# A product of zeros after each group of gathered rows, in the bank where the gathered sums are added up

## The chip, the cores and the metric

The kernel runs on one core of one Trainium2 chip. A core has a matrix engine (TensorE: PE for its products, PEld for its weight loads), VectorE (DVE), ScalarE (ACT), GpSimd (POOL) and an engine that issues transfers (SP). Each works through its own list of instructions in the order written, and they meet only at semaphores. The metric is the device time of one execution in microseconds (us).

## The reference, cut to what matters

Two layers run over x of 4 batches of 1024 tokens with 128 channels, with a layer norm after each of their parts:

```
x = layernorm(x + L0_attn(x))      # linear-attention part, 8 heads
x = layernorm(x + L0_ffn(x))       # two inner layers of windowed attention and a gated feed-forward
x = layernorm(x + L1_attn(x))      # samples 33 neighbouring rows for each token, weights and adds them
x = layernorm(x + L1_ffn(x))       # 8 experts
```

The change lies in the third line. For each token, 33 positions pos are worked out; the rows of x at floor(pos) and at the next one are fetched, weighted by head, and added:

```
g = g_lo + frac * (g_hi - g_lo)                # rows gathered at lo and hi
out_h = einsum('blshd,blhs->blhd', g, w)       # a sum over the 33 samples s
out = silu(out_h @ out_w.T)
```

## The kernel before, in words

The first two lines of the reference ("first") are done batch by batch. The third ("second") of batch b is done while the first two of batch b + 1 run: the function `run` goes once through `first` for batch 0, then in a loop of three iterations through a merged list of `first(b)` and `second(b - 1)`, and at the end (the tail) through `second` of the last batch merged with the experts. The merged order of each engine is written out ahead, from due times (`AT`, `both_steps`, `tail_steps`), and is the same in every iteration of the loop.

In `second`, the 33 samples of one tile of 128 tokens are taken in groups of three (SC = 3), so 11 groups a tile and 88 a batch (CHUNKS); half a batch (four tiles, 44 groups, BCH) shares one bank of PSUM, c0, key `("sum", j)`. A group goes through four stages:

- GpSimd issues three indirect DMAs (`gather`, L656), each of 128 rows of 256 values, into one of five buffers (GB = 5, `gat`). Before it fills a buffer anew it waits until the group that used it five groups ago has been added (`chunk_added`, semaphore `c_acc`).
- VectorE multiplies the three rows by their weights in place (step "g", L1113, semaphore `c_prod`).
- TensorE adds them (step "acc"): it waits for `c_prod`, then turns the six 128x128 halves over by a product with the identity, in f32, all into the same 128 columns of c0 (L1459). The sixth raises `c_acc`, the last of a half raises the bank's own semaphore.
- After 44 groups ScalarE copies the bank out (step "cT"), TensorE multiplies by the output weights (step "co", L1468).

Two lists share TensorE: the "acc" steps stand between steps of `first` such as the projections (L1355), the scores (L1427, L1434), the turned tiles (L1238), the spread reciprocals (L1376) and the attention products (L1389), and in the tail between steps of the experts (L1522, L1524, L1527, L1531).

A product of zeros is no new form here: in step "heads" the line L1306, `mm(att[:, j, :], identb[:], ap3(none[:], [[0, BLK]]), start=True, ...)`, multiplies the bf16 identity by a column of bf16 zeros read 512 times, to open a bank; the mask of the scores at L1427 is added by a product of the same shape and type.

Of the kernel before, what the change touches and what calls it, by code (L numbers as in the profile page):

```python
# [17 lines left out]
BLK = 512  # L18
# [36 lines left out]
def ap3(tensor_ap, dims):  # L55

    return bass.AP(tensor=tensor_ap.tensor, offset=tensor_ap.offset, ap=[tensor_ap.ap[0]] + [list(d) for d in dims])
# [211 lines left out]
def build(nc, A):  # L269
# [6 lines left out]
    with ExitStack() as ctx:  # L276
        def sb(name, shape, dt=F32):
            return ctx.enter_context(nc.sbuf_tensor(name, shape, dt))
# [18 lines left out]
        none = sb("none", [P, 1], BF16)  # L297
        cols = sb("cols", [P, 64])
        ident = sb("ident", [P, P])
        identb = sb("identb", [P, P], BF16)  # L300
# [154 lines left out]
        def reach(eng, sem, value):  # L455

            if not isinstance(value, int) or value > 0:
                eng.wait_ge(sem, value)
                if not isinstance(value, int) and eng in (nc.gpsimd, nc.sync):
                    apart(eng)  # L460

        def apart(eng):

            eng.nop(nofuse=True)

        def wait(eng, name, b, n):

            reach(eng, SEM[name], (b + (name in AHEAD)) * PER[name] + n)
# [6 lines left out]
        def wait_drained(eng, key, b):  # L475

            bank, n = where[key]
            reach(eng, drained[bank], (b + (bank in CB)) * turns[bank] + n + 1)

        def wait_free(eng, key, b):  # L480

            bank, n = where[key]
            reach(eng, drained[bank], (b + (bank in CB)) * turns[bank] + n)
            return psum[bank]

        def full(key):
            return filled[where[key][0]]
# [739 lines left out]
        def _(pe):  # L1227
# [5 lines left out]
            mm = PE.matmul  # L1233

            def turn_tiles(out, src, n=TB):

                for i in range(n):
                    ins = PE.transpose(out[:, P * i:P * (i + 1)], src(i), ident[:])  # L1238
                return ins
# [198 lines left out]
            def second(b, what, *a):  # L1438
                if what == "x2t":
                    j, = a  # L1440
                    wait(pe, "ln_out", b, 7 + j)
                    out = wait_free(pe, ("x2t", j), b)
                    turn_tiles(out, lambda i: x2[:, BLK * j + P * i:BLK * j + P * (i + 1)]).then_inc(full(("x2t", j)), 1)
                elif what == "wk":
                    t, = a
                    out = wait_free(pe, ("wk", t), b)
                    mm(out[:, 0:CW], x2[:, P * t:P * (t + 1)], wc[:], start=True, stop=True).then_inc(full(("wk", t)), 1)
                elif what == "acc":

                    n, = a  # L1450
                    j, i = divmod(n, BCH)
                    if i == 0:
                        wait_free(pe, ("sum", j), b)
                    out = psum[where[("sum", j)][0]]
                    wait(pe, "c_prod", b, n + 1)
                    c = P * (i // NCH)
                    parts = [gat[:, n % GB, s, D * h:D * (h + 1)] for s in range(SC) for h in range(2)]
                    for k, x in enumerate(parts):
                        ins = mm(out[:, c:c + P], x, ident[:], start=(i == 0 and k == 0),  # L1459
                                 stop=(i == BCH - 1 and k == len(parts) - 1), is_transpose=True, skip_group_check=True)  # L1460
                    ins.then_inc(SEM["c_acc"] if i < BCH - 1 else full(("sum", j)), 1)
                elif what == "co":
                    j, = a
                    wait_drained(pe, ("sum", j), b)
                    apart(pe)
                    out = wait_free(pe, ("co", j), b)
                    for i in range(TB):
                        ins = mm(out[:, P * i:P * (i + 1)], cT[:, P * i:P * (i + 1)], ow2[:], start=True, stop=True)  # L1468
                    ins.then_inc(full(("co", j)), 1)
# [36 lines left out]
            def expert(what, q):  # L1506
# [25 lines left out]
                ins.then_inc(moe_full(what, q), 1)  # L1532

            run(pe, first, second, moe)
            moe_drained(pe, "vs", QA - 1)
            for m in range(B):
# [130 lines left out]
```

## Time and profile before

| | us |
|---|---|
| median of 3 runs | 2609.62 |
| lowest, highest | 2607.42, 2620.22 |
| the profiled execution | 2605.33 |
| its span, first to last instruction | 2603.5 |

The profile is of one execution. Busy time is what an engine's instructions took; idle time before a group is given with what ended it ("releaser"). The chain is the work that ended last, followed back from the last instruction. The granted clock of TensorE stands as a share of full speed: 1.00 is 2.4 GHz and 0.50 is 1.2 GHz, and a value between is a mean over a stretch that had both. Batch 0's `first` runs alone to about 430 us, the loop from there to about 2030 us, and the tail after it; groups of gathered rows are added from 472 to 2449 us.

### The profile page before, as it was taken

How to read it: one execution, taken by the hardware profiler on the slowest of the kernel's cores; microseconds unless marked ns; L12 is line 12 of the kernel's file. 1: busy time of each engine (PE TensorE's matmuls, PEld its weight loads, DVE VectorE, ACT ScalarE, POOL GpSimd, SP SyncE). 2: the span in 40 equal slices, each digit the busy share in tenths (PEclk: the TensorE clock that was granted, in tenths of full speed). 3: DMA queues.
4: the chain of work that ended last, by engine and by line, in shares of the span. 5: the costliest groups of instructions: out<-in, count | busy, mean ns of one | idle time of the engine just before them, and what ended most of it. 6: DMA issues, size and time to landing. Idle time of an engine off the chain costs nothing.

```text
span 2603.5 us, 35069 instructions
## 1 busy us (share of the span) xinstructions
PE 1791.6 (69%) x12489; PEld 1160.7 (45%) x12489; DVE 1312.8 (50%) x2221; ACT 1082.2 (42%) x2403; POOL 1149.4 (44%) x1136
## 2 busy tenths in 40 slices
PE   2577867458777665577786755766885377777895
PEld 1344534345445433354454333544552155555564
DVE  3675735456576334665664346646652333332225
ACT  3265653345554343355444434544543222222342
POOL 0000000766566505765566137745662367777300
PEclk9898988778898877789888877888997577778796
DMA  3010000333223312332233223322331422333202
GB/s 104 5 26 13 17 17 17 91 97 90 73 85 90 77 34 63 97 96 76 80 92 88 46 41 97 99 74 78 89 91 43 109 87 87 90 92 92 68 1 57
DMA packets 95402, 180.15 MB, mean 69 GB/s; under 512 B 21352, under 2 KB 52208, under 8 KB 94960
## 3 DMA queue, kind: packets, MB, share of 16 engines
q0 software_dynamic: 50688, 138.48, 19.5%
q1 hardware_dynamic: 44528, 39.27, 5.5%
q8 instruction: 107, 1.75, 0.3%
q14 instruction: 79, 0.65, 0.1%
HBM read 152.50 MB, written 8.39 MB: 62 GB/s over the span
## 4 chain that ended last, share of the span: by engine, by line
PE 34%; DVE 19%; issue 17%; ACT 10%; POOL 10%; another core or an unknown queue 8%; DMA 1%; SPq 1%; DVEq 0%; POOLq 0%; ACTq 0%
POOL pool_c L656 9%; PE c L1459 4%; PE pb L1355 3%; DVE pool_c L1113 3%; PE pa L1355 3%; DVE ssq L1018 2%; ACT prob L786 2%; PE tb L1238 2%; PE ta L1238 2%; PE ta L1376 2%; PE pb L1416 1%; PE pa L1397 1%; PE tb L1389 1%; PE pb L1407 1%
## 5 line engine op out<-in xcount | busy, mean ns | idle before, releaser
L656 POOL DMA_INDIRECT pool_c<-rows_of_x,idx x1056 | 1089.9, 1032 | 861.7 <-issue 282.9
L1113 DVE TENSOR_TENSOR pool_c<-pool_c 128x768 f32<-128x768 f32 x352 | 339.4, 975 | 219.7 <-DMA pool_c<-rows_of_x,idx 157.2
L1459 PE MATMUL c<-ident,pool_c 128*128 128x128 f32 x2112 | 352.8, 309 | 111.3 <-DVE pool_c L1113 79.7
L1459 PEld LDWEIGHTS c<-ident,pool_c 128*128 128x128 f32 x2112 | 289.1, 162 | 235.9 <-issue 158.2
L705 ACT COPY pool_a<-ta 128x512 f32<-128x512 f32 x200 | 117.8, 589 | 294.8 <-remote 115.2
L648 POOL MEMSET pool_a<- 128x2048 f32 x4 | 7.2, 1806 | 428.9 <-PE pa L1407 428.8
L786 ACT ACTIVATE prob<-sc,nmax 128x128 f32<-128x128 f32 x512 | 180.4, 383 | 32.7 <-DVE nmax L1028 19.4
L1355 PE MATMUL pa<-wqkv,pool_a 128*128 128x512 f32 x192 | 121.8, 721 | 58.4 <-DVE pool_a L1071 45.5
L1355 PE MATMUL pb<-wqkv,pool_a 128*128 128x512 f32 x192 | 118.8, 704 | 51.0 <-DVE pool_a L1071 27.8
L1028 DVE TENSOR_REDUCE nmax<-sc 128x8 f32<-128x1024 f32 x64 | 77.5, 1210 | 141.0 <-remote 134.6
L1018 DVE TENSOR_REDUCE ssq<-pool_a 128x16 f32<-128x1024 f32 x64 | 77.9, 1218 | 108.8 <-ACT pool_a L762 99.1
L1376 PE MATMUL ta<-ident,rinv 128*64 128x128 f32 x1024 | 85.7, 296 | 62.6 <-DVE rinv L1033 38.1
L786 ACT ACTIVATION_READ_ACCUMULATOR prob<-sc,nmax 128x1 f32 x512 | 113.7, 222 | 0.0
L861 ACT ACTIVATE prob<-prob 128x512 f32<-128x512 f32 x64 | 40.3, 630 | 166.8 <-DVE prob L1151 129.9
L1376 PEld LDWEIGHTS ta<-ident,rinv 128*64 128x64 f32 x1024 | 62.5, 145 | 81.7 <-issue 66.9
L1389 PE MATMUL tb<-pool_a,vring 128*64 128x64 f32 x1024 | 84.3, 246 | 20.9 <-issue 20.8
L1389 PE MATMUL tb<-pool_a,vmix 128*64 128x64 f32 x1024 | 85.4, 248 | 18.7 <-issue 18.7
L744 ACT ACTIVATE lnq<-lnc 128x512 f32<-128x512 f32 x32 | 20.1, 628 | 175.8 <-DVE lnc L996 115.8
L1407 PE MATMUL pb<-pool_a,w 128*128 128x512 f32 (+1 forms) x96 | 63.7, 752 | 38.0 <-ACT pool_a L754 19.9
L1041 DVE TENSOR_TENSOR pool_a<-tb,pool_a 128x512 f32<-128x512 f32 x64 | 43.9, 686 | 89.2 <-remote 56.0
L1088 DVE TENSOR_TENSOR pool_a<-pool_a 128x1024 f32<-128x1024 f32 x64 | 78.4, 1225 | 19.8 <-remote 11.7
L1080 DVE TENSOR_TENSOR pool_a<-pool_a,rot 128x512 f32<-128x512 f32 x128 | 85.2, 706 | 0.1
(353 smaller groups left out, 3632.8 us busy)
## 6 DMA issues: line engine op xcount, KB each, us to landing
pool_c<-rows_of_x,idx POOLq DMA_INDIRECT x1056
vmix<-vring SPq DMA_DIRECT2D x128, 128.0 KB
rows_of_x<-x2tok SPq DMA_DIRECT2D x8, 512.0 KB
xtok<-in_x SPq DMA_DIRECT2D x4, 512.0 KB, 5.3
x_of_all<-x2tok SPq DMA_DIRECT2D x4, 512.0 KB, 3.4
x2tok<-x_of_all SPq DMA_DIRECT2D x8, 256.0 KB, 3.1
out<-pool_a SPq DMA_DIRECT2D x8, 256.0 KB, 2.4
wqkv<-in_wqkv SPq DMA_DIRECT2D x1, 1536.0 KB
```

The source lines that it names most:

```text
L656: pool.indirect_dma_start(gat[:, n % GB, s, :], None, table, bass.IndirectOffsetOnAxis(ap=idx[:, t, SC * c + s:SC * c + s + 1], axis=0),). ...
L705: nc.scalar.copy(dst, src[:, :] if view is None else view(src)).then_inc(empty(key), 1)
L786: ins = nc.scalar.activation(prob[:, n % 2, pr, e, :], sc[:, e, P * pr:P * (pr + 1)], ACT.Exp, bias=nmax[:, n % 2, e, pr:pr + 1], accum_ou ...
L1018: V.tensor_reduce(ssq[:, t % 2, 0, :], sq[:, :, :].rearrange("p w (h d) -> p (w h) d", h=HB), AXX, ALU.add).then_inc(SEM["b_ss"], 1)
L1080: V.tensor_tensor(r2[:, :, :, at:at + 32], qn[:, :, :, o:o + 32], ap3(rot[:, l, t, 1, 0, at:], [[DH, 2], [0, HB], [1, 32]]), ALU.mult).the ...
L1113: V.tensor_tensor(g4, g4, wv, ALU.mult).then_inc(SEM["c_prod"], 1)
L1238: ins = PE.transpose(out[:, P * i:P * (i + 1)], src(i), ident[:])
L1355: mm(out[:, :], hT[:, P * n:P * (n + 1)], wqkv[:, l, c:c + INNER], start=True, stop=True).then_inc(full(key), 1)
L1376: ins = mm(out[DH * e:DH * (e + 1), c:c + P], ap3(rinv[:, n % 2, h:h + 1], [[0, DH]]), ident[:], start=True, stop=True, skip_group_check=True)
L1389: ins = mm(out[DH * e:DH * (e + 1), P * pr + HALF * half:P * pr + HALF * (half + 1)], v[:, 2 * pr + e, :], PT[:, n % 2, pr, e, q], start=T ...
L1407: mm(out[0:w, :], w1[:, l, c:c + w], hn[:, :], start=True, stop=True).then_inc(full(key), 1)
L1459: ins = mm(out[:, c:c + P], x, ident[:], start=(i == 0 and k == 0), stop=(i == BCH - 1 and k == len(parts) - 1), is_transpose=True, skip_g ...
```

## The change

Ahead of the wait of each "acc" step but the first of a half, TensorE is given one more product: the bf16 identity (128x128) times the zero column read 512 times, added (start=False) into all 512 columns of the same bank c0. It adds zero to what lies there. It has no wait and raises no semaphore. The first group of each half (i == 0) gets none, so there are 43 x 2 x 4 = 344 of them.

```
--- before.py
+++ after.py
@@ -1452,6 +1452,9 @@
                     if i == 0:
                         wait_free(pe, ("sum", j), b)
                     out = psum[where[("sum", j)][0]]
+                    if i:
+                        for _ in range(1):
+                            mm(out[:, :], identb[:], ap3(none[:], [[0, BLK]]), start=False, stop=False, skip_group_check=True)
                     wait(pe, "c_prod", b, n + 1)
                     c = P * (i // NCH)
                     parts = [gat[:, n % GB, s, D * h:D * (h + 1)] for s in range(SC) for h in range(2)]
```

## Rows read from the trace of the kernel before

**Rows 1.** The page, part 1: busy us (share of the span) and instructions.

```profile
PE 1791.6 (69%) x12489; PEld 1160.7 (45%) x12489; DVE 1312.8 (50%) x2221; ACT 1082.2 (42%) x2403; POOL 1149.4 (44%) x1136
```

**Rows 2.** The page, part 4: the chain that ended last, by engine, by line.

```profile
PE 34%; DVE 19%; issue 17%; ACT 10%; POOL 10%; another core or an unknown queue 8%; DMA 1%; SPq 1%; DVEq 0%; POOLq 0%; ACTq 0%
```

**Rows 3.** Windows: us, each engine's busy time (instructions), PEclk, DMA share, GB/s.

```profile
100.00:430.00 330.00, 243.08 (x1942) 141.42 (x1942) 185.25 (x311) 186.06 (x492) 1.80 (x1) 0.91 0.08 19
430.00:475.00 45.00, 20.74 (x275) 13.34 (x276) 20.96 (x43) 10.00 (x11) 16.53 (x17) 0.68 0.27 42
2030.00:2450.00 420.00, 289.74 (x1375) 205.60 (x1374) 138.37 (x229) 99.60 (x152) 274.85 (x280) 0.75 0.32 86
475.00:2450.00 1975.00, 1365.61 (x9254) 892.56 (x9252) 999.79 (x1584) 798.87 (x1756) 1126.47 (x1105) 0.82 0.30 81
```

**Rows 4.** The chain between 475 and 2450 us, by line.

```profile
by line: issue 20.5%; POOL pool_c L656 12.4%; another core or an unknown queue 10.8%; PE c L1459 4.8%; DVE pool_c L1113 3.5%; PE pb L1355 2.8%; PE pa L1355 2.5%; PE tb L1238 1.8%; DVE ssq L1018 1.8%; PE ta L1238 1.7%; PE ta L1376 1.6%; PE p
```

**Rows 5.** Groups by line, 475 to 2450 us: busy us, mean ns, idle before, releasers.

```profile
L656 POOL DMA_INDIRECT pool_c<-rows_of_x,idx x1041 | 1074.9, 1033 | 792.8 <-issue 278.7 <-PE c L1459 218.5 <-DVE idx L1181 212.0
L1459 PE MATMUL c<-ident,pool_c 128*128 128x128 f32 x2100 | 350.0, 309 | 98.6 <-DVE pool_c L1113 67.0 <-issue 31.0
```

**Rows 6.** Who waited for whom, 475 to 2450 us: total us, times, longest.

```profile
POOL pool_c L656 <- PE c L1459: 218.5, 88, 11.3
...
DVE pool_c L1113 <- DMA pool_c<-rows_of_x,idx: 157.2, 67, 5.2
...
PE c L1459 <- DVE pool_c L1113: 67.0, 19, 18.1
```

**Rows 7.** Line L1459, its durations: ns least/median/most, first and last start.

```profile
L1459 PE MATMUL c<-ident,pool_c x2112: 269/273/477, 471.9 to 2448.8; 128*128 128x128 f32 x192
```

**Rows 8.** Timeline of TensorE: start us, us, line, count; half and full clock.

```profile
438.03 0.63 PE L1306 MATMUL sc<-none,identb 128*128 128x512 bf16 x1
438.59 0.70 PE L1311 MATMUL sc<-pool_a 128*64 128x128 f32 x4
...
445.66 0.39 PE L1306 MATMUL sc<-none,identb 128*128 128x512 bf16 x1
445.98 0.44 PE L1311 MATMUL sc<-pool_a 128*64 128x128 f32 x4
...
596.42 0.59 PE L1427 MATMUL sc<-band,identb 128*128 128x512 bf16 x2
```

**Rows 9.** Line L1427, its durations: ns least/median/most, first and last start.

```profile
L1427 PE MATMUL sc<-band,identb x128: 379/379/634, 125.8 to 1937.9; 128*128 128x512 bf16 x128
```

**Rows 10.** Timeline of TensorE around two groups of gathered rows.

```profile
570.65 0.42 PE L1459 MATMUL c<-ident,pool_c 128*128 128x128 f32 x1
...
571.72 0.89 PE L1238 MATMUL tb<-ident,pool_a 128*128 128x128 f32 x4
572.44 0.82 PE L1459 MATMUL c<-ident,pool_c 128*128 128x128 f32 x6
573.10 0.60 PE L1238 MATMUL ta<-ident,prob 128*128 128x128 f32 x4
573.53 0.60 PE L1238 MATMUL tb<-ident,prob 128*128 128x128 f32 x4
573.97 0.82 PE L1459 MATMUL c<-ident,pool_c 128*128 128x128 f32 x6
574.63 1.02 PE L1355 MATMUL pb<-wqkv,pool_a 128*128 128x512 f32 x2
```

**Rows 11.** Windows of a stretch of turned tiles alone, and after it.

```profile
401.70:405.00 3.30, 3.30 (x16) 3.03 (x15) 0.69 (x1) 2.52 (x5) 0.00 (x0) 0.50 0.01 2
405.10:408.00 2.90, 2.47 (x9) 1.07 (x7) 0.00 (x0) 2.48 (x4) 0.00 (x0) 1.00 0.29 85
```

**Rows 12.** Timeline of TensorE in the first of these windows.

```profile
401.95 1.06 PE L1238 MATMUL c<-ident,xm 128*128 128x128 f32 x4
...
404.51 0.86 PE L1238 MATMUL c<-ident,xm 128*128 128x128 f32 x4
```

More of the change, by code:

```diff
@@ L1454, in second @@
                     out = psum[where[("sum", j)][0]]
+                    if i:
+                        for _ in range(1):
+                            mm(out[:, :], identb[:], ap3(none[:], [[0, BLK]]), start=False, stop=False, skip_group_check=True)
                     wait(pe, "c_prod", b, n + 1)
```

## The prediction, made blind

> **What bounds the kernel now.** I read the busy times first: no engine is full, TensorE has the most at 69% of the span, VectorE 50% [rows 1]. So the end is set by waits between engines, and the next view is the chain: 34% of it runs on TensorE, 19% on VectorE, 10% on GpSimd, 17% is issue and 8% has no owner [rows 2]. The windows then say where: between 475 and 2450 us, 1975 of 2604 us, the gathered rows are added; TensorE is busy 1366 of these 1975 us (69%) and idle for 609, its mean granted clock is 0.82 [rows 3]. In this stretch the adding line L1459 makes up 4.8% of the chain, the gathers L656 12.4% [rows 4]. L1459 is busy for 350 us there, the largest group on TensorE, and TensorE waits for VectorE's product of gathered rows only 19 times (67 us); the other way round GpSimd waits 88 times (218.5 us) for a group to be added before it may gather again, and VectorE 67 times (157.2 us) for a gather to land [rows 5, 6]. The reader is to see a ring (gather, weight, add, gather) that shares TensorE with another list of steps, in which now the one and now the other is late.
>
> **The change, part by part.** Nothing is removed, no wait added, no transfer moved. 344 products are added (43 x 2 halves x 4 batches), all on TensorE, each with one weight load.
>
> *Price of one.* The same product stands at L1306: from its start to the next start 0.56 us at half clock (438.03 to 438.59) and 0.32 us at full clock (445.66 to 445.98), but the next one there is of another tile, 128*64 [rows 8]. Two of the same shape in a row (L1427) take 0.59 us together, at full clock, and one lasts 379 ns from start to recorded end [rows 8, 9]: the second starts 0.59 - 0.38 = 0.21 us after the first. At half clock I double this to 0.43. So one costs between 0.21 and 0.32 us at full clock, 0.43 and 0.56 at half. I take the low pair (0.216 and 0.43), because what follows at L1459 is a full 128*128 tile, as at L1427. How many run at which clock: one product of L1459 lasts 0.42 us at half clock [rows 10] and 273 ns at full (the median) [rows 7]; the mean of 309 ns [rows 5] puts (309 - 273) / (420 - 273) = 24% at half clock. Mean price 0.76 x 0.216 + 0.24 x 0.43 = 0.267 us, 344 x 0.267 = 92 us of TensorE's time. By the dear pair 0.76 x 0.32 + 0.24 x 0.56 = 0.378 us, 130 us.
>
> *Where it lies.* The product has no wait, so it runs as soon as the step before it is done. Where the group would have waited for its rows anyway (19 waits of 350 groups [rows 6]) it costs nothing. Otherwise the group follows at once on a step of the other list: the groups at 572.44 and 573.97 stand back to back with turned tiles and a projection [rows 10]. There the group, and all that follows it in TensorE's list, starts 0.216 us later, until TensorE next waits for something else. Queued behind it are the six products of the group, then the next step of the other list; for these wait GpSimd (the buffer), ScalarE and VectorE (the turned tiles, the projections). So of 92 us the part counts that lies on the chain. The group that it stands in front of is the best measure: L1459 takes 4.8% of 1975 us = 95 us of the chain, out of 350 us busy [rows 4, 5], that is 27%. 0.27 x 92 = 25 us. Bounds: 0 (all in TensorE's 609 idle us) and 92 to 130 (all on the path).
>
> *What the clock gives back.* More work on TensorE can lift its granted clock where it stands at half, and then everything on TensorE runs faster there. From the stretch with the least of both to the long one: busy 46%, clock 0.68 (430 to 475 us) against 69% and 0.82 [rows 3], 0.14 for 0.23. The products add 92 / 1975 = 4.7% of busy time, which at this slope would be 0.028; but only the 24% that run at half clock can lift anything, so 0.007. TensorE's part of the chain in the stretch is about 0.34 x 1975 = 671 us [rows 2]; a clock of 0.827 for 0.82 shortens it by 671 x 0.007 / 0.827 = 6 us. That the two go together at all is not safe: in the tail (2030 to 2450) TensorE is busy 69% as well and the clock is only 0.75, and batch 0's stretch has 74% and 0.91 [rows 3], so the busy share alone does not set it. Bounds: nothing, and the 0.91 of batch 0's stretch, 671 x (1 - 0.82 / 0.91) = 66 us.
>
> *A rule weighed.* Four turned-tile steps, 16 f32 transposes and nothing else, ran from 401.95 to 405.2 us at a clock of 0.50, and the next stretch stood at 1.00 [rows 11, 12]: here transposes by themselves are followed by the full clock. The Trainium skill, in "TensorE: Matmul & The Clock Gate", Part 4 (PE-mode transpose), has it that work in transpose mode does not count as busy for the clock. By this rule the gathered groups would leave the clock low and the added product would be the only thing in them that lifts it, so the give-back would go toward its upper bound (some 2564 us in all); by the row they count already, and the product adds 0.216 us to a group of 6 x 0.11 = 0.65 us that is busy anyhow. I go by the row.
>
> *Sum.* 25 - 6 = +19 us, against the profiled execution's own 2605.3 us: 2624 us. That execution lies 4.3 us under the median of the runs shown (2609.6); on the median the sum is 2629. I predict 2627.
>
> **The rivals.**
>
> *The clock wins (faster).* If the product fills the holes that let the clock fall while TensorE waits, the whole stretch goes toward the 0.91 that batch 0 has. Then 25 us are paid and 66 given back: 2605 + 25 - 66 = 2564 us, and halfway there 2584. It decides from a clock of about 0.852 on, where 671 x (1 - 0.82 / 0.852) = 25 us. For it: a quarter of the groups run at half clock [rows 5, 7, 10], and the product stands just ahead of a wait. Against: it is short (0.216 us at full clock), it comes right after other work and not in the middle of the long waits, of which one lasts 18.1 us [rows 6], and the groups behind it are already work that is followed by the full clock [rows 11].
>
> *Hidden (no change).* If the part on the chain is not the 27% of L1459 but near nothing, because the steps after a group mostly wait for ScalarE or VectorE, the 609 idle us of TensorE [rows 3] swallow the 92: some 8 us paid, 6 given back, 2607 us (2612 on the median). For it: TensorE is idle for 31% of the stretch. Against: the idle time stands in few long pieces, and a group is seldom next to one [rows 6, 10].
>
> *The ring pays (clearly slower).* GpSimd waits 88 times for an added group [rows 6]. If the ring sets the pace and the other list is then late behind it, half of the products or more come onto the path at the dear price: 0.5 x 130 = 65, less 6 given back: 2664 us; all of them: 2605 + 130 = 2735 us. For it: the gathers are the largest line of the chain, 12.4% [rows 4]. Against: five buffers let the ring run ahead, and L1459's own part is 27%.
>
> **How the numbers follow.** The forecast (20 to 40% of the products' time on the path, a small give-back; 2615 to 2645 us) gets 0.54, the ring 0.12, hidden 0.22, the clock 0.12. A measurement of this kernel can tell about 0.5% from no change, 13 us around 2609.6. Of the forecast some 0.06 lies under 2622.7. So slower 0.54 - 0.06 + 0.12 = 0.60, same 0.22 + 0.06 = 0.28, faster 0.12. The range 2596 to 2664 takes in the forecast, all of hidden and the ring up to half of the products; outside are most of the clock's 0.12 and the far part of the ring.
>
> **What would show it.** The price: 344 bf16 products more at the new line, 0.21 us after each other's neighbour at full clock. The path: TensorE's busy time in the gather stretch up by about 92 us, and L1459 with the new line together at 5 to 7% of the chain there. The clock: 0.82 to 0.83 in that stretch; 0.85 or more speaks for the first rival. GpSimd's waits for L1459: near 218 us and 88 times if the ring is not the bound, well above if it is. The prediction is wrong if the time does not rise although the clock stays (the part on the path is mis-sized), or if the clock rises by more than 0.03.

## The result, and the profile after

The kernel with the added products takes 2644.62 us (median of 12 runs) against 2616.56 us (12 runs) of the kernel before on the same chip: ratio 1.0108, 95% interval 1.0079 to 1.0137, some 28 us slower. The forecast was 2627 us, +19 on the profiled execution. Its profiled execution took 2637.8 us.

In the lines of after, L1457 is the added product, and L1462 is the adding line that was L1459 before. In TensorE's list the added product stands directly ahead of its group's wait; steps of the other list can stand between it and the group before. So the "after" of the title is not directly after: that place is one of the experiments.

The busy times and the chain by engine, from the page of after (to be set against [rows 1, 2]):

```profile
PE 1841.5 (70%) x12833; PEld 1169.3 (44%) x12833; DVE 1303.1 (49%) x2221; ACT 1082.9 (41%) x2403; POOL 1135.1 (43%) x1136
...
PE 34%; DVE 18%; issue 15%; ACT 10%; another core or an unknown queue 10%; POOL 10%; DMA 2%; SPq 1%; DVEq 0%; POOLq 0%; ACTq 0%
```

There are 344 products more, and TensorE is busy for 50 us more, not for the 92 that the prediction gave as a sign: the rest of its work has become shorter, as the clock stands higher (the adding line, below, is an example). The windows of after, as in [rows 3] (us, busy time of each engine with its instructions, then PEclk, DMA share, GB/s):

```profile
100.00:430.00 330.00, 239.80 (x1942) 138.72 (x1942) 188.48 (x319) 185.71 (x492) 1.80 (x1) 0.92 0.08 19
475.00:2480.00 2005.00, 1412.76 (x9577) 900.50 (x9576) 987.71 (x1581) 798.32 (x1755) 1108.98 (x1103) 0.83 0.29 80
2040.00:2480.00 440.00, 305.36 (x1480) 208.57 (x1481) 140.82 (x235) 102.51 (x158) 272.18 (x280) 0.76 0.33 90
```

The first line is batch 0's stretch, where no product was added: it has nearly the same clock and busy time as before (0.92 and 240 us against 0.91 and 243). The window of the gathers is taken 30 us longer (2005 against 1975), because the last product of L1462 starts at 2480.3 us where that of L1459 started at 2448.8 [rows 7]. Its granted clock is 0.83 where it was 0.82 [rows 3]; TensorE's busy share in it went from 69% to 70%.

The new line's durations and the timeline around one of its products (as [rows 7, 10]):

```profile
L1457 PE MATMUL c<-none,identb x344: 376/379/634, 469.2 to 2476.3; 128*128 128x512 bf16 x172
```

```profile
569.33 0.60 PE L1238 MATMUL tb<-ident,prob 128*128 128x128 f32 x4
569.77 0.38 PE L1457 MATMUL c<-none,identb 128*128 128x512 bf16 x1
569.98 0.82 PE L1462 MATMUL c<-ident,pool_c 128*128 128x128 f32 x6
570.64 1.02 PE L1355 MATMUL pb<-wqkv,pool_a 128*128 128x512 f32 x2
```

The reader is to see that it starts where the four turned tiles before it end (569.33 + 4 x 0.11) and that the group follows 0.21 us later. Over all 344, the median from its start to the group's start is 216 ns at full clock and 427 ns at half; 281 run at full clock, 63 at half, which makes 87.6 us of TensorE's time.

The groups and the waits of the stretch, as in [rows 5, 6]:

```profile
L656 POOL DMA_INDIRECT pool_c<-rows_of_x,idx x1039 | 1058.3, 1019 | 840.2 <-PE c L1462 277.1 <-issue 267.0 <-DVE idx L1181 213.7
L1462 PE MATMUL c<-ident,pool_c 128*128 128x128 f32 x2092 | 339.5, 300 | 111.0 <-DVE pool_c L1113 61.1 <-issue 46.4 <-ACT pool_a L853 1.5
L1457 PE MATMUL c<-none,identb 128*128 128x512 bf16 x342 | 144.5, 423 | 10.1 <-issue 10.1
```

```profile
POOL pool_c L656 <- PE c L1462: 277.1, 122, 11.4
...
DVE pool_c L1113 <- DMA pool_c<-rows_of_x,idx: 143.8, 68, 5.2
...
PE c L1462 <- DVE pool_c L1113: 61.1, 18, 18.1
...
PEld c L1462 <- DVE pool_c L1113: 59.6, 34, 12.9
```

One product of the adding line takes 300 ns in the mean where it took 309: fewer of them meet half clock. TensorE's wait for the weighted rows has hardly changed (18 times for 19), so the new product hides behind it no more often than its few cases allow. Such a wait can also be recorded at the group's weight load, 34 times here; before it was this line, which [rows 6] leave out:

```profile
PEld c L1459 <- DVE pool_c L1113: 63.5, 31, 12.9
```

Most of the waits at products are waits at weight loads too. Counted once each over the whole trace, 33 of the 352 groups waited for rows before and 37 after, more than the prediction's 19 of 350, but still about one in ten. GpSimd waits for an added group 122 times for 88.

### The profile page after: what moved, and what is told of

Read it like the earlier page. It is cut to its first block, busy times and chain, and to the rows that moved or that the text cites. A ratio compares the mean times of both kernels' runs of the same rounds, so it can differ in the third digit from the quotient of the medians.

```text
span 2635.9 us, 35757 instructions
## 1 busy us (share of the span) xinstructions
PE 1841.5 (70%) x12833; PEld 1169.3 (44%) x12833; DVE 1303.1 (49%) x2221; ACT 1082.9 (41%) x2403; POOL 1135.1 (43%) x1136
## 4 chain that ended last, share of the span: by engine, by line
PE 34%; DVE 18%; issue 15%; ACT 10%; another core or an unknown queue 10%; POOL 10%; DMA 2%; SPq 1%; DVEq 0%; POOLq 0%; ACTq 0%
POOL pool_c L656 9%; PE c L1462 4%; DVE pool_c L1113 3%; PE pb L1355 3%; PE pa L1355 2%; DVE ssq L1018 2%; ACT prob L786 2%; PE tb L1238 2%; PE ta L1238 2%; PE pa L1397 2%; PE pb L1416 2%; DVE pool_a L1071 1%; DMA pool_c<-rows_of_x,idx 1%; PE c L1457 1%
## 5 line engine op out<-in xcount | busy, mean ns | idle before, releaser
L656 POOL DMA_INDIRECT pool_c<-rows_of_x,idx x1056 | 1075.6, 1019 | 909.7 <-DVE idx L1181 278.4
L1462 PE MATMUL c<-ident,pool_c 128*128 128x128 f32 x2112 | 343.8, 301 | 123.7 <-DVE pool_c L1113 73.8
L1462 PEld LDWEIGHTS c<-ident,pool_c 128*128 128x128 f32 x2112 | 286.7, 156 | 241.1 <-issue 147.6
L1457 PE MATMUL c<-none,identb 128*128 128x512 bf16 x344 | 145.6, 423 | 10.1 <-issue 10.1
L1434 PE MATMUL sc<-keyT,pool_a 64*64 64x128 f32 x2048 | 80.7, 277 | 17.3 <-issue 17.3
L1041 DVE TENSOR_TENSOR pool_a<-tb,pool_a 128x512 f32<-128x512 f32 x64 | 43.9, 686 | 88.9 <-remote 66.8
L1389 PE MATMUL tb<-pool_a,vmix 128*64 128x64 f32 x1024 | 78.5, 241 | 13.2 <-issue 12.9
L1407 PE MATMUL pa<-pool_a,w 128*128 128x512 f32 (+1 forms) x96 | 63.3, 747 | 33.2 <-ACT pool_a L754 25.8
```

The lines of the kernel that those rows point to most:

```text
L656: pool.indirect_dma_start(gat[:, n % GB, s, :], None, table, bass.IndirectOffsetOnAxis(ap=idx[:, t, SC * c + s:SC * c + s + 1], axis=0),). ...
L1407: mm(out[0:w, :], w1[:, l, c:c + w], hn[:, :], start=True, stop=True).then_inc(full(key), 1)
L1434: ins = mm(out[HALF * half:HALF * (half + 1), e, P * pr:P * (pr + 1)], qTs[rows, t % 2, pr, HALF * half:HALF * (half + 1)], keys, start=Fa ...
L1457: mm(out[:, :], identb[:], ap3(none[:], [[0, BLK]]), start=False, stop=False, skip_group_check=True)
```

## The experiments

Each kernel was timed against the kernel before on the same chip; only ratios are compared, as chips differ (before took 2612.9, 2644.9 and 2615.7 us on the three used here, four kernels on each, in the order in which they stand below). Edits are shown against the changed kernel. "Clock" is the granted clock, mean over all runs of the kernel, against that of the kernel before on the same chip.

What a higher clock is worth is needed to read them. Over the runs of the kernel before alone, time falls with the run's clock by 0.9, 1.0 and 1.2 us for each 0.001 on the three chips (correlation -0.4 to -0.5, so this is loose). TensorE's 34% of the chain [rows 2] gives nearly the same: 0.34 x 2603.5 / 0.83 = 1.07 us for each 0.001. I use 1.0. What a kernel would have lost at an unchanged clock, its gross cost, is then its loss plus 1.0 us for each 0.001 of clock that it gained. This sum is worked out, not measured.

**Two products in place of one.**

```diff
-                        for _ in range(1):
+                        for _ in range(2):
```

> Two products of zeros ahead of each group instead of one (688 in all). Theory 1 (array time on the path): the first added 88 us of TensorE's time and 28 us to the median, about a third of it; the second runs in the same place, so it costs about as much again, a little less if the clock rises further: +45 to +60 us against the kernel before, ratio 1.017 to 1.023, clock 0.84 to 0.86. Rival (the clock pays back): the second product lifts the clock more than it costs and the time is at or under that of one product, ratio 1.011 or less. Rival (hidden by waits): the first only took up waits, then the second adds more than the first: ratio 1.025 or more.

Measured: 1.0212 (1.0183 to 1.0241), 55 us; clock 0.848 against 0.824. The second product costs about as much as the first, and the clock rises again, by some 0.009. Gross 55 + 24 = 79 us of some 175 us of products. The chain of waits of this kernel between 475 and 2460 us, by line, says the same in another way, beside that of a second profile of the changed kernel (run "again", below):

```profile
by line: issue 18.2%; another core or an unknown queue 10.6%; POOL pool_c L656 7.0%; PE c L1462 6.3%; PE c L1457 4.0%; DVE pool_c L1113 3.0%; PE pb L1355 2.7%; PE pa L1355 2.5%; PE tb L1238 1.9%; PE pa L1397 1.8%; DVE ssq L1018 1.7%; PE ta 
```

```profile
by line: issue 18.1%; POOL pool_c L656 13.4%; another core or an unknown queue 11.1%; PE c L1462 4.9%; DVE pool_c L1113 3.4%; PE pa L1355 2.6%; PE pb L1355 2.3%; PE tb L1238 1.9%; PE c L1457 1.7%; DMA pool_c<-rows_of_x,idx 1.5%; PE ta L1238
```

L1457 has 4.0% of 1985 us = 79 us with two products and 1.7% = 34 us with one. (The page of the first profile of after has it at 1% of the span, rounded, 13 to 40 us.) So 39 to 45% of the products' own time lies on the chain in these two profiles, and it is the new line itself that stands there.

**A product of 64 columns.** The same count of instructions and weight loads.

```diff
-                            mm(out[:, :], identb[:], ap3(none[:], [[0, BLK]]), start=False, ...
+                            mm(out[:, 0:64], identb[:], ap3(none[:], [[0, 64]]), start=False, ...
```

> The same 344 products, each 64 columns wide instead of 512: the instructions, their weight loads and their places stay, an eighth of the array time is left. Theory 1 (array time on the path): a product of 64 columns takes some 0.03 to 0.06 us, 10 to 20 us in all, a third of it on the path: +3 to +7 us, ratio 1.001 to 1.003. Rival 2 (the extra pair of instructions and the weight load of 98 ns are what costs): the whole +28 us stays, ratio 1.008 to 1.013. The clock should stay at 0.83.

Measured: 1.0045 (1.0016 to 1.0073), 12 us; clock 0.828, +0.004. More than half of the cost is gone with the columns. But the step from its start to the group's is now 28 ns at full and 72 ns at half clock, some 12.5 us for all, and the gross cost of 12 + 4 us is no less than that. It was repeated (last but one run).

**The product in the tail alone**, 86 of 344.

```diff
-                    if i:
+                    if i and isinstance(b, int):
```

> The product only for the last batch's groups, in the tail: 86 of the 344. If all products cost alike: a quarter of 28 us, +7 us, ratio 1.003. By the two traces, where the delay against the kernel before is 30 us by the end of the loop and 32 us at the end, the tail's products cost 0 to +4 us, ratio 1.000 to 1.0015, and the loop's carry the rest. If the tail were where the clock pays (it stands lowest there, 0.75): faster, ratio 0.998 or less.

Measured: 1.002 (0.9999 to 1.004), 5 us; clock +0.005. A quarter of the products, by its interval 0 to 10 us: whether the tail is dearer or cheaper than the loop, where a quarter of 28 us would be 7, can't be told from it.

**Products of zeros beside a wait instead.** None at the groups; four at the head of each feed-forward pair, into its own bank, ahead of the wait for the normalised block.

```diff
                     if f == 0:
+                        out = wait_free(pe, ("gate", l, j, f), b)
+                        for _ in range(4):
+                            mm(out[:, :], identb[:], ap3(none[:], [[0, BLK]]), start=True, stop=True)
                         wait(pe, "f_hn", b, 2 * l + j + 1)
...
-                    if i:
-                        for _ in range(1):
-                            mm(out[:, :], identb[:], ap3(none[:], [[0, BLK]]), start=False, ...
```

> No product at the gathered groups; instead four products of zeros, of the same shape, ahead of TensorE's wait for the normalized input of each feed-forward stage (16 stages, 64 products), into the bank that the gate's product then opens anew. TensorE waits there 0.5 to 4 us anyway, so the products lie beside the wait. If the clock is worth something where it is lifted without delaying work (the give-back term of the prediction): the 12 f32 products of a stage run at 0.43 us a pass instead of 0.85, up to 5 us a stage, a fifth of it on the path: -5 to -20 us, ratio 0.993 to 0.998, clock 0.835 to 0.84. If the clock gives nothing back: 0 to +4 us.

Measured: 0.9977 (0.9954 to 0.9999), 6 us faster; clock 0.832, +0.007. The 64 products cost nothing that the time shows. Who waits where they stand, in this kernel and then in the one before (waits of TensorE: total us, times, longest):

```profile
PE pa L1410 <- ACT pool_a L754: 17.6, 7, 3.5
PE pb L1410 <- ACT pool_a L754: 12.7, 8, 2.1
```

```profile
PE pa L1407 <- ACT pool_a L754: 24.1, 7, 4.4
PE pb L1407 <- ACT pool_a L754: 19.9, 8, 3.0
```

Both have 15 such waits, together 30.3 us for 44.0, so 0.9 us shorter each. Four products take 4 x 0.216 = 0.86 us: they sit inside the waits. All of them ran at full clock, as their lines show:

```profile
L1405 PE MATMUL pa<-none,identb x32: 378/379/381, 193.4 to 1912.1; 128*128 128x512 bf16 x32
L1405 PE MATMUL pb<-none,identb x32: 378/379/381, 256.5 to 1981.2; 128*128 128x512 bf16 x32
```

What they give is most likely the clock: +0.007 is worth some 7 us by the sum above, and 6 were measured. The same wait for the bank, moved ahead without the products, was not run.

**The product behind the wait for the rows.**

```diff
+                    wait(pe, "c_prod", b, n + 1)
                     if i:
                         for _ in range(1):
                             mm(out[:, :], identb[:], ...
-                    wait(pe, "c_prod", b, n + 1)
```

> The same 344 products, but behind TensorE's wait for the weighted rows instead of ahead of it: none of them can lie in that wait any more. Theory 1 (array time on the path; the wait covers only some 19 of 350 groups): nearly as before, +28 to +34 us against the kernel before, ratio 1.010 to 1.013. Rival (most products of the change were hidden in that wait, and only the rest was paid): the price goes toward the full 88 us, ratio 1.02 or more.

Measured: 1.0054 (1.0028 to 1.0081); clock +0.012. This looked like half the cost, and no theory asked for that. It was repeated (below), and the repeat gave the whole cost.

**The product behind its own group**, after the signal that the group is added.

```diff
-                    if i:
-                        for _ in range(1):
-                            mm(out[:, :], identb[:], ...
...
                     ins.then_inc(SEM["c_acc"] if i < BCH - 1 else full(("sum", j)), 1)
+                    if i < BCH - 1:
+                        for _ in range(1):
+                            mm(out[:, :], identb[:], ...
```

> The product behind the six of its own group, after the semaphore that gives the buffer back, 43 for each half as before. The steps of the other list are late by the same time, the group itself and the gather that waits for it are not late by their own product. Theory 1 (TensorE's list as a whole): +20 to +30 us, ratio 1.008 to 1.0115. Rival 3 (the ring: what costs is the late release of the buffer; GpSimd's waits for an added group went from 88 to 122): the cost falls to that of the 64-column product or less, +12 us or under, ratio 1.0045 or less, and the waits go back to about 88.

Measured: 1.009 (1.0055 to 1.0124), 24 us; clock +0.012. Here the buffer is released before the product runs, so the product can't hold up GpSimd at its own group, and the loss is the same within the intervals. GpSimd's waits remain above those of before all the same:

```profile
POOL pool_c L656 <- PE c L1459: 253.9, 100, 7.4
```

So a later release by 0.2 us of a group's own buffer is not what the time is lost to. What costs in each of the three places is then, by elimination, the delay of what stands behind in TensorE's own list. Later groups stand there too, so the ring as a whole is not ruled out by this run.

**Four products of 128 columns.** The columns of one, four times the instructions and weight loads.

```diff
-                        for _ in range(1):
-                            mm(out[:, :], identb[:], ap3(none[:], [[0, BLK]]), ...
+                        for _ in range(4):
+                            mm(out[:, P * _:P * (_ + 1)], identb[:], ap3(none[:], [[0, P]]), ...
```

> Four products of 128 columns ahead of each group instead of one of 512: the same columns, four pairs of weight load and product. The runs so far (64 columns +12 us, 512 +28, two of 512 +55) fit 9 us for each pair of instructions and 18 us for each 512 columns. If a pair has such a price of its own: 4 x 9 + 18 = +55 us, ratio 1.021. If only the columns count (theory 1, and the 64-column run was high by chance): +28 us, ratio 1.011. The timeline tells whether the weight loads (98 ns each) or the columns (53 ns at full clock by the 216 ns of 512) set their pace.

Measured: 1.0105 (1.0072 to 1.0137), 28 us, the cost of the one product; clock +0.013, its gain too. Their durations:

```profile
L1457 PE MATMUL c<-none,identb x1376: 216/219/314, 473.1 to 2523.4; 128*128 128x128 bf16 x197
```

One lasts 216 ns from start to recorded end, but in the timeline they follow each other every 56 to 58 ns at full clock and 106 to 107 at half. So of the two, columns and instructions, it is the columns that are paid for; the weight loads, 98 ns each in the median, lie beside.

**More products of zeros beside waits.** The four of above, and three ahead of each variance product's wait, two ahead of each down product's: 192 in all, none at the groups.

```diff
+                    out = wait_free(pe, ("var", m), b)
+                    for _ in range(3):
+                        mm(out[:, :], identb[:], ap3(none[:], [[0, BLK]]), start=True, stop=True)
                     wait(pe, "ln_square", b, m + 1)
-                    out = wait_free(pe, ("var", m), b)
...
+                    out = wait_free(pe, key, b)
+                    for _ in range(2):
+                        mm(out[:, :], identb[:], ap3(none[:], [[0, BLK]]), start=True, stop=True)
                     wait_drained(pe, ("up", l, j, FB - 1), b)
                     apart(pe)
-                    out = wait_free(pe, key, b)
```

> No product at the gathered groups; products of zeros where TensorE waits for others: four ahead of each feed-forward stage as in the run before, and three ahead of each variance product, two ahead of each second feed-forward product, each into the bank that is then opened anew (64 + 96 + 32 = 192 products, some 50 us). If the clock pays wherever the work lies beside a wait: -8 to -20 us, ratio 0.992 to 0.997, clock 0.84 or more. If a pair of instructions has a price of its own of 0.03 us, 192 of them take back 5 us: ratio 0.997 to 1.000. If the products outlast the waits: 1.000 or more.

Measured: 0.9921 (0.989 to 0.9952), 21 us faster; clock 0.838, +0.014. This is the version that clearly beats both kernels. It has the clock that the changed kernel has, without what that one pays. By the sum above the clock accounts for 14 of the 21 us; the other 7 I can't name, and they lie within the interval (some 8 us to either side). The bank waits that moved with the products were not tried by themselves.

**Again: the changed kernel, the product behind the wait, and the thin product**, on one chip.

> The change as it is, beside the same product inside the wait and the 64-column one on one chip: the runs so far gave 1.0108 ahead of the wait, 1.0054 inside it and 1.0045 at 64 columns, but not beside each other. If the place matters: 1.008 to 1.014 here, and inside at 1.003 to 1.008 again. If the gap was between chips or runs: this and the one inside lie within 0.4% of each other.

> The product behind the wait for the weighted rows, once more, on one chip with the one ahead of it. If the place matters (a product behind the wait runs while the group's weight loads are made, one ahead of it delays more): 1.003 to 1.008. If it does not: within 0.4% of the one ahead, 1.008 to 1.013.

> The 64-column product once more. If only the columns count, as four products of 128 columns (1.0105, like one of 512) say: 344 products of 0.03 to 0.07 us, 13 us, a third on the path: 1.001 to 1.003. If the pair of instructions has a price at least when it is alone: 1.0045 again.

Measured: 1.0114 (1.0088 to 1.014) with the clock up by 0.015; 1.0102 (1.007 to 1.0134), clock +0.0135; 1.0041 (1.0015 to 1.0067), clock +0.002. Side by side on one chip the place of the product makes no difference: ahead and behind the wait lose 1.1 and 1.0%; behind the group, on another chip, it was 0.9%. The first run behind the wait, 0.5% on another chip, stands apart (the two intervals only just meet, 1.007 to 1.0081), and why is not known. The thin product's loss is real.

**Four of the six products of each group.** No zeros; the last gathered row of each group is left out of the sum, which takes 704 products, an estimated 94 us of TensorE's time at [rows 5]'s mix of the two clocks, away from the same place.

```diff
-                    parts = [gat[:, n % GB, s, D * h:D * (h + 1)] for s in range(SC) for h in range(2)]
+                    parts = [gat[:, n % GB, s, D * h:D * (h + 1)] for s in range(SC) for h in range(2)][:4]
```

> No product of zeros; of the six products of each group only the first four are made (the last of the three gathered rows is left out of the sum). That takes 704 products of 0.109 us at full and 0.213 us at half clock, some 94 us, from TensorE at the very place where the change adds 88 us. Theory 1 (a part of TensorE's time at this place lies on the path, 27% by the chain's share): -25 us, less some 6 us that a lower clock takes: -15 to -30 us, ratio 0.989 to 0.994. Rival (the cost comes from the new instructions themselves, not from TensorE's time at this place): 0 to -5 us, ratio 0.998 or more.

Measured: 1.0002 (0.9978 to 1.0025), no change; clock 0.810 against 0.824. Its window and its adding line:

```profile
475.00:2450.00 1975.00, 1307.14 (x8522) 819.79 (x8520) 995.08 (x1578) 795.87 (x1750) 1131.98 (x1102) 0.79 0.29 81
```

```profile
L1459 PE MATMUL c<-ident,pool_c 128*128 128x128 f32 x1387 | 260.4, 319 | 108.8 <-DVE pool_c L1113 69.6 <-issue 38.7
```

The clock of the stretch falls from 0.82 [rows 3] to 0.79 and the mean of one product rises from 309 ns [rows 5] to 319. The work that went was transposes alone, and the clock went with it. The prediction weighed a rule and put it aside: the Trainium skill, "TensorE: Matmul & The Clock Gate", Part 4 (PE-mode transpose), has it that such work doesn't count as busy for the clock in the same way. By that rule the clock should have stayed where it was; this run speaks against it here. By 1 us for each 0.001 the fall costs 15 us, so by this sum a gross gain of 15 us was taken back whole.

The time is what the rival in the expectation forecast (0.998 or more): that the new instructions cost, and not TensorE's time at this place. Four products of 128 columns, at the price of one, speak against a price per instruction. But 15 of 94 us is 16%, far below the 43 to 51% that added products cost gross (next section), so taking away here is not the reverse of adding, and no run shows why.

## Why the forecast held and where its steps did not

*The price of one product: right.* 0.216 us at full clock and 0.43 at half were put in; 216 and 427 ns were measured, and the dear pair (0.32, 0.56) did not come. Four products of 128 columns show why the cheap pair holds: the columns set the step.

*How many run at half clock: a little high.* 24% were put in, 63 of 344 (18%) ran so. The total is 87.6 us, for 92.

*The part on the path: too small.* This step failed. The prediction gave the products the 27% that L1459 has of itself on the chain, 25 us. The chain shows 39% in the second profile of the changed kernel and 45% with two products. The gross cost says the same: 30 + 15 = 45 us of 88 in the second comparison. In the first it is 28 + 14 = 42 us, if the clock of before, of which that chip has only the profile's 0.831 on record, is taken as the 0.824 of the other chips against 0.838; by the two profiles (0.831 and 0.841) it is 38. That is 43 to 51%, over the top of the 20 to 40% that the forecast named. The group behind the product was no measure for it. TensorE as a whole was nearer: added up over all its lines, its pieces of the chain in the stretch before come to 577 us (the 671 of the prediction took the whole span's 34% for the stretch's) of 1366 us busy, 42%. That a line without a wait of its own is on the path about as often as its engine is fits this, but was not tried elsewhere; the removal above (16%) does not fit. A part of the gap may be a cost per group that no column sets: gross costs of about 14 us (64 columns, mean of two), 43 (512 columns) and 79 (two of 512), for 12.5, 88 and 175 us of products, lie near a line that meets zero columns at some 9 us and rises by 0.4. A proportional cost would be some 6 us for the 64 columns; with 7 us to either side the first of the two runs (16) just excludes it and the second (12) does not. What the fixed part would be was not found.

*What the clock gives back: too small as well.* 0.007 and 6 us were put in, as only products at half clock were taken to lift anything. The mean clock over the runs rose by 0.015 in the second comparison (0.010 to 0.014 in the first, as above), some 15 us. In the window the rise from 0.82 to 0.83 could be seen, but a window's two digits can't tell 0.007 from 0.015. The argument that a product at full clock lifts nothing is the fault: with two products the clock rose by 0.024, and 64 products beside waits lifted it by 0.007, though every one of them in the profile lasted 378 to 381 ns, the full-clock duration.

*The sum: near by two misses that cancel in part.* The 25 us paid became about 43, the 6 given back about 15: 28 us lost instead of 19. That the total came out near is luck, as the cost was short by 18 us and the give-back by 9. The rest of the gap from 2627 to 2644.6 is the starting point: 12 runs put the kernel before at 2616.6 us, and the prediction started between 2605.3 and 2609.6.

*The clock wins: the point from which it decides was not reached.* The stretch stood at 0.83, 0.852 was asked for. That a higher clock saves time is borne out: where the products stand ahead of waits, the same +0.014 goes with 0.9921.

*Hidden: no.* Even with the waits at weight loads counted, 33 of 352 groups wait for their rows before, and 37 after; there is little to hide in.

*The ring pays: not at its price, though two of its marks came.* GpSimd's waits for an added group went from 218.5 us and 88 times [rows 6] to 277.1 and 122, "well above". By the prediction's own test the ring would be the bound. But the product behind the group, which cannot delay that group's own release, loses as much. This sign was badly chosen: GpSimd can wait longer whenever TensorE runs late, for whatever reason. With the first profile's 122 times stand 104 in the second (247.1 us), so it also wanders by a sixth between executions. The other mark is the part on the path: this rival asked for half of the products or more, and 43 to 51% came. It is the dear price that did not come, nor a loss near its 59 us. Whether the ring carries a share of the delay was not separated from the rest.

*The share of L1459 and the new line on the chain: as forecast* (5 to 7%): 4.9 + 1.7 = 6.6% in the second profile.

## What to carry to other kernels

Work put into an engine's list without a wait of its own can be on the path for a larger part than the line next to it is: here some 45% of its time, where the neighbour's share of the chain said 27% and the engine's own 42%. In this kernel a rise of TensorE's granted clock came with products of zeros, and it paid where they stood ahead of waits that could hold them: the same clock made this kernel 1.1% slower with 344 products in line and 0.8% faster with 192 ahead of waits. Taking work off TensorE brought nothing, and the clock fell: look at the granted clock before counting the saved time.

## What was not expected of the hardware

Taking an estimated 94 us of transposes off the busiest engine moved the time by nothing (1.0002) and the clock by -0.015. I had expected a clear part of the 94 us to show.

The chain puts 8% before and 10% after on "another core or an unknown queue", though there is one core. A timeline of the kernel before shows what one such piece is made of (start us, us, engine, line; in brackets the idle time before and its releaser):

```profile
1953.27 0.34 PE L1389 MATMUL tb<-pool_a,vring 128*64 128x64 f32 x4 [0.19 <-issue]
...
1954.80 0.95 POOL L656 DMA_INDIRECT pool_c<-rows_of_x,idx  x1 [0.30 <-issue]
...
1963.56 0.95 POOL L656 DMA_INDIRECT pool_c<-rows_of_x,idx  x1 [0.30 <-issue]
1966.92 0.69 DVE L1041 TENSOR_TENSOR pool_a<-tb,pool_a 128x512 f32<-128x512 f32 x1 [10.92 <-remote]
1967.64 1.65 POOL L656 DMA_INDIRECT pool_c<-rows_of_x,idx  x1 [3.14 <-remote]
```

TensorE's last product for the tile is recorded as ended at 1953.61 us, and VectorE's L1041, which reads it, starts 13.3 us later, after a row of gathers that GpSimd issues back to back (0.95 us each, 0.30 apart). Whether the gathers hold up the signal, a record of TensorE is missing, or L1041 waited for another of its inputs was not tried; it stays open, and at a tenth of the span it is the next thing to look at.
